# Expert blocks written out, routing reordered, down weights issued by SyncE, rows loaded four blocks at a time

## The edit

In `route`, ScalarE forms the next group's tanh before the shared expert instead of after it, and VectorE adds the shared expert's result of a group one group later, between `routing` and `slots`. In `experts`, all 320 blocks are written out and no loop is left; the expert numbers of a batch are loaded into 32 registers at once at the batch's start, on ScalarE and on TensorE, instead of 8 at a time. SyncE issues the down weights, eight experts to a transfer, between the first row loads, instead of ScalarE issuing four to a transfer at the stage's start. Row loads take four blocks instead of two; the ring of eight blocks stays.

```diff
-XR, XC = 8, 2
+XR, XC = 8, 4
 YR, YC = 8, 4
-CHUNK = 4
+CHUNK = 8
...
             for g in range(N_G):
                 if g + 1 < N_G:
                     copies(g + 1)
+                    sigmoids(g + 1)
                 shared(g)
-                if g + 1 < N_G:
-                    sigmoids(g + 1)
...
                 routing(g)
+                if g > 0:
+                    shared(g - 1)
                 slots(g)
                 order(g)
-                shared(g)
+            shared(N_G - 1)
...
-            for i in range(E_R):
-                step(i, i, None)
-            for b in range(2):
...
-            with eng.Fori(2, B) as b:
...
         def _(sp):
+            def load(i):
+                if i >= XR:
+                    sp.wait_ge(s_turn, i - XR + XC)
+                sp.dma_start(xs[:, i % XR:i % XR + XC],
+                             xs_dram[i * P:(i + XC) * P, :].rearrange("(a p) n -> p a n", p=P)
+                             ).then_inc(x_loaded[i % XR // XC], 16)
...
+            for i in range(0, BLOCKS, XC):
+                load(i)
+                e = i // XC * CHUNK
+                if e < E_R:
+                    sp.dma_start(down[:, e:e + CHUNK], ins["down_w"][e:e + CHUNK].rearrange("e p n -> p e n")
+                                 ).then_inc(down_loaded[e // CHUNK], 16)
+                if i % YC == 0 and i >= 3 * YC:
+                    store(i - 3 * YC)
...
         def _(act):
-            for e in range(0, E_R, CHUNK):
-                act.dma_start(down[:, e:e + CHUNK], ins["down_w"][e:e + CHUNK].rearrange("e p n -> p e n")
-                              ).then_inc(down_loaded[e // CHUNK], 16)
...
+            for i in range(BLOCKS):
+                if i >= E_R:
+                    u = (i - E_R) % BODY
+                    if u == 0:
+                        act.load(experts_now, kept.table[0:1, 2 + i - E_R:2 + i - E_R + BODY])
+                        chosen = [act.snap(r, min_val=0, max_val=E_R - 1) for r in experts_now]
+                    if i >= E_R + 4:
                         act.wait_ge(s_up, i - 3)
...
         def _(pe):
...
+            for i in range(BLOCKS):
+                pe.wait_ge(x_loaded[i % XR // XC], i // XR * 16 + 16)
+                if i >= 2:
                     pe.wait_ge(s_xt, i - 1)
...
+                if i >= 1:
+                    project(i - 1)
+                if i >= 2:
+                    back(i - 2)
```

More of the change, by code:

```diff
@@ L1114, in experts, with batch_of @@
         added, out_stored, asked = sem("added"), sem("out_stored"), sem("asked")
-        def loop(eng, step, head=None):
-            for i in range(E_R):
-                step(i, i, None)
-            for b in range(2):
[L1121 to L1124, removed]
-            with eng.Fori(2, B) as b:
[L1126 to L1137, removed]
+        def batch_of(i):
+            return (i - E_R) // BODY if i >= E_R else None
         block = ctx.enter_context(nc.Block())
@@ L1142, in _ @@
         def _(sp):
-            def load(i, u):
-                if later(i, XR):
+            def load(i):
+                if i >= XR:
                     sp.wait_ge(s_turn, i - XR + XC)
[L1146 to L1150, removed]
+                sp.dma_start(xs[:, i % XR:i % XR + XC],
+                             xs_dram[i * P:(i + XC) * P, :].rearrange("(a p) n -> p a n", p=P)
+                             ).then_inc(x_loaded[i % XR // XC], 16)
@@ L1151, in store @@
+            def store(i):
                 for parity in range(2):
-                    sp.wait_ge(s_y[parity], turn_of(u, b, 2) + YC // 2)
-                sp.dma_start(y_dram[bass.ds(i * P, YC * P), :].rearrange("(a p) n -> p a n", p=P),
-                             y[:, u % YR:u % YR + YC]).then_inc(y_stored[u % YR // YC], 16)
+                    sp.wait_ge(s_y[parity], (i + YC) // 2)
+                sp.dma_start(y_dram[i * P:(i + YC) * P, :].rearrange("(a p) n -> p a n", p=P),
+                             y[:, i % YR:i % YR + YC]).then_inc(y_stored[i % YR // YC], 16)
@@ L1156, in finish @@
             def finish(b):
                 sp.wait_ge(added, (b + 1) * BODY)
[L1158 to L1166, removed]
+                sp.dma_start(out[b].rearrange("(t p) c -> p t c", p=P), pers.x1[:, b * GT:(b + 1) * GT]
+                             ).then_inc(out_stored, 16)
@@ new lines, in _ @@
+            for i in range(0, BLOCKS, XC):
[6 more added lines that the diff above has]
+                    store(i - 3 * YC)
+                b = batch_of(i)
+                if b is not None and b >= 2 and (i - E_R) % BODY == LAG + 12:
@@ L1167, in step @@
                     finish(b - 2)
-            loop(sp, step)
             for i in range(BLOCKS - 3 * YC, BLOCKS, YC):
-                store(i, i, None)
+                store(i)
             finish(B - 2)
@@ L1177, in _, with keep @@
         def _(act):
-            for e in range(0, E_R, CHUNK):
-                act.dma_start(down[:, e:e + CHUNK], ins["down_w"][e:e + CHUNK].rearrange("e p n -> p e n")
-                              ).then_inc(down_loaded[e // CHUNK], 16)
[L1182 to L1190, removed]
-                act.wait_ge(s_dn, i + 1)
[L1192 to L1200, removed]
+            experts_now = [act.alloc_register(f"expert_{k}") for k in range(BODY)]
+            chosen = []
+            def keep(i):
+                act.wait_ge(s_dn, i + 1)
+                if i >= YR:
+                    act.wait_ge(y_stored[i % YR // YC], i // YR * 16)
+                act.activation(y[:, i % YR], ps_y[:, i % 2, 0:D], ACT.Copy).then_inc(s_y[0], 1)
+            for i in range(BLOCKS):
[5 more added lines that the diff above has]
+                    if i >= E_R + 4:
                         act.wait_ge(s_up, i - 3)
@@ L1204, in step, with project @@
                 act.wait_ge(s_turn, i + 1)
-                if later(i, 2):
+                if i >= 2:
                     act.wait_ge(s_up, i - 1)
[L1207 to L1212, removed]
+                act.activation(x_t[:, i % 2], ps_x[:, i % 2, 0:D], ACT.Copy).then_inc(s_xt, 1)
+                if i >= 3 and i % 2:
+                    keep(i - 3)
+            keep(BLOCKS - 2)
         @block.tensor
         def _(pe):
[L1216 to L1224, removed]
+            experts_now = [pe.alloc_register(f"expert_{k}") for k in range(BODY)]
+            chosen = []
+            def project(i):
                 pe.wait_ge(s_xt, i + 1)
-                if n is not None:
+                if i >= E_R:
                     pe.wait_ge(s_now, i - E_R + 1)
-                if later(i, 2):
+                if i >= 2:
                     pe.wait_ge(s_relu, i - 1)
@@ L1231, in project @@
                     part = slice(c * P, (c + 1) * P)
-                    mm = pe.matmul(ps_h[:, u % 2, 0:P], up[:, i, part] if n is None else now_up[:, u % 4, part],
-                                   x_t[:, u % 2, part], start=(c == 0), stop=(c == C2 - 1))
+                    mm = pe.matmul(ps_h[:, i % 2, 0:P], up[:, i, part] if i < E_R else now_up[:, i % 4, part],
+                                   x_t[:, i % 2, part], start=(c == 0), stop=(c == C2 - 1))
                 mm.then_inc(s_up, 1)
-            def back(i, u, b, n):
-                pe.wait_ge(s_g, i + 1)
[L1238 to L1254, removed]
+            def back(i):
+                nonlocal chosen
+                if i < E_R:
+                    if i % CHUNK == 0:
+                        pe.wait_ge(down_loaded[i // CHUNK], 16)
+                    w = down[:, i]
+                else:
+                    u = (i - E_R) % BODY
+                    if u == 0:
+                        pe.load(experts_now, kept.table[0:1, 2 + i - E_R:2 + i - E_R + BODY])
+                        chosen = [pe.snap(r, min_val=0, max_val=E_R - 1) for r in experts_now]
+                    w = down[:, bass.ds(chosen[u], 1)].rearrange("p a n -> p (a n)")
+                pe.wait_ge(s_g, i + 1)
+                if i >= 2:
+                    pe.wait_ge(s_y[i % 2], i // 2)
+                pe.matmul(ps_y[:, i % 2, 0:D], act_g[:, i % 2], w, start=True, stop=True).then_inc(s_dn, 1)
@@ L1255, in step @@
+            for i in range(BLOCKS):
+                pe.wait_ge(x_loaded[i % XR // XC], i // XR * 16 + 16)
+                if i >= 2:
                     pe.wait_ge(s_xt, i - 1)
                 for c in range(C2):
-                    mm = pe.transpose(ps_x[:, u % 2, c * P:(c + 1) * P], xs[:, u % XR, c * P:(c + 1) * P], pers.ident[:])
+                    mm = pe.transpose(ps_x[:, i % 2, c * P:(c + 1) * P], xs[:, i % XR, c * P:(c + 1) * P], pers.ident[:])
                 mm.then_inc(s_turn, 1)
-                if later(i, 1):
-                    project(i - 1, u - 1, None if b is None or isinstance(i, int) and i == E_R else u + 1)
@@ L1261, in step @@
[L1261 to L1268, removed]
+                if i >= 1:
+                    project(i - 1)
+                if i >= 2:
```

(42 more changed lines are left out.)

## What the kernel has to compute

```python
x = x + tanh(g_xattn) * xattn(layernorm(x), ctx)      # 16 heads of 64
x = x + tanh(g_ffn) * ffn(layernorm(x))

def ffn(x):                       # T = 4096 tokens, H = 256
    scores = sigmoid(x @ router_w.T)                  # 64 experts
    # best 4 of 8 groups by the sum of their top 2 of (scores + bias),
    # then the best 8 experts in them; weights normalised, times 2.5
    combine = route(scores, correction_bias)
    acc = 0
    for e in range(64):
        acc += combine[:, e:e+1] * (relu2(x @ up_w[e]) @ down_w[e])   # 256 -> 128 -> 256
    return acc + relu2(x @ shared_up_w) @ shared_down_w               # 256 -> 512 -> 256
```

## Baseline

| | |
|---|---|
| median of 3 runs | 3114.87 us |
| profiled execution | 3116.45 us, span 3114.7 us |
| mean granted TensorE clock | 0.905 |
| TensorE matmul busy | 2504.7 us (80%) |
| VectorE busy | 2136.0 us (69%) |
| GpSimd busy | 1928.4 us (62%) |
| ScalarE busy | 1130.7 us (36%) |
| DMA | 299.00 MB, 96 GB/s over the span |

### One profiled run, no edit

One profiled execution on the slowest core, in us unless ns is written; L12 is line 12 of the kernel. 1 busy time (PEld: TensorE's weight loads), 2 busy tenths in 40 slices (PEclk: granted clock), 3 DMA queues, 4 the chain that ended last, 5 costly groups with the idle time before them and its releaser, 6 DMA issues. The chain is left out here.

```text
span 3114.7 us, 50240 instructions
## 1 busy us (share of the span) xinstructions
PE 2504.7 (80%) x13430; PEld 1522.6 (49%) x13431; DVE 2136.0 (69%) x4937; ACT 1130.7 (36%) x2592; POOL 1928.4 (62%) x2523
## 2 busy tenths in 40 slices
PE   4999999999999999999999999343443198777771
PEld 2555555555555555555555554232332186566661
DVE  5877777777787787787887888654554254655564
ACT  3444444444444444444444444010110044444440
POOL 3776776776776776776876877155465400444446
PEclk9999999999999999999999999576676599998885
DMA  6211111111111111111111111411111476676664
GB/s 235 66 66 44 66 66 44 66 66 44 66 65 44 66 55 54 66 45 64 56 54 66 44 65 37 125 78 76 63 80 80 145 225 182 204 218 204 208 210 138
DMA packets 209179, 299.00 MB, mean 96 GB/s; under 512 B 20898, under 2 KB 178531, under 8 KB 208867
## 3 DMA queue, kind: packets, MB, share of 16 engines
q1 hardware_dynamic: 172578, 222.56, 21.7%
q0 software_dynamic: 24576, 67.14, 6.5%
q10 hardware_dynamic: 11968, 8.66, 0.9%
HBM read 170.37 MB, written 127.93 MB: 96 GB/s over the span
## 5 line engine op out<-in xcount | busy, mean ns | idle before, releaser
L457 ACT ACTIVATE e<-scores 128x1024 f32<-128x1024 f32 x520 | 534.1, 1027 | 922.8 <-PE scores L363 922.8
L528 POOL TENSOR_SCALAR e<-e 128x1024 f32<-128x1024 f32 x520 | 697.9, 1342 | 48.9 <-ACT e L457 5.6
L623 DVE TENSOR_TENSOR e_sum<-e_sum,e 128x1024 f32<-128x1024 f32 x391 | 595.2, 1522 | 2.4 <-POOL e L528 2.3
L403 PE MATMUL ps_o<-e,v 128*64 128x512 f32 x2088 | 565.1, 620 | 0.4 <-POOL e L528 0.4
L363 PE MATMUL scores<-q_t,k_t 64*128 64x512 f32 x3120 | 503.5, 427 | 24.8 <-DVE affine L566 9.3
L375 PE MATMUL ps_kv<-w,ctx_t 128*128 128x256 f32 x3072 | 507.4, 302 | 7.6 <-DVE ctx_t L573 7.6
L375 PEld LDWEIGHTS ps_kv<-w,ctx_t 128*128 128x128 f32 x3072 | 401.1, 191 | 196.8 <-issue 183.2
L1321 POOL DMA_INDIRECT land<-results_in_blocks,index x256 | 243.7, 952 | 400.1 <-DVE x L1281 183.8
L363 PEld LDWEIGHTS scores<-q_t,k_t 64*128 64x128 f32 x3120 | 257.8, 185 | 404.4 <-issue 246.4
L522 POOL TENSOR_TENSOR k_rot<-rope_c,rope_s 128x64 f32<-128x64 f32 x513 | 164.5, 321 | 372.5 <-ACT e L457 371.1
L797 POOL DMA_INDIRECT rows_in_blocks<-f_x_nat,index x256 | 255.8, 999 | 208.3 <-DVE at L1039 132.7
(11 more groups left out here) (171 smaller groups left out, 3576.1 us busy)
## 6 DMA issues: line engine op xcount, KB each, us to landing
w<-w_pairs SPq DMA_DIRECT2D x65, 768.0 KB, 4.3
rows_in_blocks<-nothing SPq DMA_DIRECT2D x64, 640.0 KB, 4.7
x_nat<-rows_in_blocks SPq DMA_DIRECT2D x160, 256.0 KB
results_in_blocks<-y_rows SPq DMA_DIRECT2D x80, 512.0 KB
wo<-in_L_xattn_Wo SPq DMA_DIRECT2D x66, 128.0 KB, 4.2
x_nat<-in_ctx SPq DMA_DIRECT2D x64, 128.0 KB, 3.8
down_all<-in_L_ffn_down_w ACTq DMA_DIRECT2D x16, 512.0 KB, 8.9
w_pairs<-w_split SPq DMA_DIRECT2D x8, 768.0 KB, 7.5
```

The costliest lines, as they stand in the source:

```text
L403: mm = pe.matmul(ps_o[hh * DH:(hh + 1) * DH, :], v[:, buf, tile, hh * DH:(hh + 1) * DH], e[:, tile % 4, hh * N:(hh + 1) * N], start=(tile ...
L457: act.activation(e[:, c % 4], scores[:, c % 2], ACT.Exp, scale=SCALE).then_inc(s_exp, 1)
L528: pool.tensor_scalar(e[:, c % 4], e[:, c % 4], EXP_HI, EXP_LO, ALU.min, ALU.max).then_inc(s_clip, 1)
L623: dve.tensor_tensor(total, e[:, 0] if c == 2 else total, e[:, tile % 4], ALU.add).then_inc(s_sum, 1)
```

## A guess before measuring

Routing was taken as paced by VectorE's small instructions, experts by each block's round through TensorE, ScalarE and VectorE with DMA traffic. 35 + 12 + 48 + 7 = 102 us gave 3013, put at 3005 us for clock, range 2930 to 3065.

## On the chip

Change in run time: +1.1%.

The changed kernel takes 3157.69 us (median of 10 runs, 3149.24 to 3160.32), the kernel before 3120.69 us beside it: ratio 1.0113, interval 1.0094 to 1.0131. It is slower by about 36 us. The profiled executions span 3160.0 and 3114.7 us, a difference of 45.3 us, and the traces say where it arises.

The account below looks back on a forecast made before the run.

Parts of the forecast that it names:

- the expert numbers, loaded 32 at a time: Dynamic blocks: ScalarE's fetches cost 74.4 us; one load a batch pays its fixed part once; 7 us off the first two batches.
- Writing out the blocks: Dynamic blocks: the 192 looped blocks fall from 1.95 to 1.70 us each, cheaper fetches included, 48 us off.
- Routing: Routing stage: VectorE's 31 us wait at the shared expert's addition goes and part of the rank wait is filled, 35 us off.
- Start of the experts: Expert stage's start: first transpose waits 40.5 us for rows behind the down weights; interleaving them on SyncE takes 12 us off.
- The prediction's way to a slower kernel: Expert stage: late four-block loads and stores holding copies put 256 dynamic blocks at 2.2 us, about 3148 us; slower 0.05.

## Afterwards

### Why the prediction was wrong

The prediction was 3005 us, faster by 110 us; the kernel came out about 36 us slower. Sizes below that come from a ratio go with the 3120.69 us of the kernel before and assume that another chip changes both kernels alike, which was not shown.

- **Main cause: the expert numbers, loaded 32 at a time.** The prediction took ScalarE's 74.4 us of waiting at these loads, said that one load of 32 a batch pays its fixed part once instead of four times, and put it down as a gain; TensorE's own load was not in its sum. ScalarE's total did fall, from 95 to 68 us. But TensorE ran on for only about 2 us of ScalarE's load of 8.5 us and then stood idle for 6.64 us at the head of a batch; with loads of 8 numbers (2.98 us) its waits for ScalarE's copies had been 1.5 us on average. TensorE's own load came two blocks later, took 7.5 us (0.59 us for 8 numbers before) and left it idle for another 5.85 us. With fetches of 8 put back alone the ratio to the kernel before went from 1.0113 to 0.9927, about 58 us (by the length of a batch, 67.5 to 58.0 us, 76 us over eight). With row loads of two blocks in both, and on one chip, fetches of 8 took 3048.11 us and loads of 32 took 3141.6 us, 93 us more. With both loads of 32 kept and TensorE's moved under ScalarE's the ratio went to 0.9984, about 40 us: most of the loss was that they came one after the other. The step that failed summed an engine's time in loads instead of asking how long TensorE waits in one piece.

- **Writing out the blocks: not shown by itself.** The prediction gave it, with the cheaper fetches, 48 us. With fetches of 8 and two-block row loads put back, what is left of the change runs at ratio 0.9856, 45 us faster; 23 us of these are the routing (next point), so about 22 us, an estimate across two chips, are left for the written-out blocks together with the new issue of the down weights. No run separates these two.

- **Routing: right direction, too large.** The prediction took 35 us, the wait at the shared expert's addition and part of that for the ranks. The new order alone, in the kernel before, gave ratio 0.9927, 23 us. The wait for the ranks did go, from 35.0 to 0.9 us, but VectorE's waits moved: the one a step ahead of the ranks grew from 8.1 to 43.0 us, and at the addition 28.9 of 31 us stayed.

- **Start of the experts: 12 us expected, about none left, and the wait was misread.** The prediction saw the first transpose wait 40.5 us for its rows and took the down weights for what went ahead of them. In the kernel before that wait ended 3.3 us after the row loads were issued, at 2470.78 us; it was the end of the routing that the transpose waited for. What the weights cost came behind it: ScalarE issued sixteen transfers ahead of its first copy, and TensorE waited 19.20 us more for that copy (start, us; idle time in brackets):

```profile
2470.78 23.11 ACTq L1179 DMA_DIRECT2D down_all<-in_L_ffn_down_w  x16
...
2474.06 1.12 PE L1257 MATMUL ps_x<-ident,x_nat 128*128 128x128 f32 x4 [40.46 <-DMA x_nat<-rows_in_blocks]
...
2494.38 1.22 PE L1232 MATMUL ps_hid<-x_nat,up_all 128*128 128x128 f32 x4 [19.20 <-ACT x_nat L1207]
```

  From the first row load's issue to the first up projection the changed kernel takes 5.1 instead of 23.6 us, 18.5 us won. But its static blocks then took 95.7 instead of 77.8 us, with 32 us of the chain in copies that wait for stores. So nothing is left of that gain: the first dynamic batch begins 14 us earlier than before, and the last scatter of the routing had already started 14 us earlier. The Trainium skill, page "DMA: Bandwidth & Descriptors", section "Issuing engines are not separate DMA queues", states that issuing from several engines only saves the sequencer's time to start a transfer, usually small beside the transfer itself. The trace agrees: one of the sixteen issues took 1.44 us on average, where its 512 KB landed after 8.9 us (median). Small as one is, sixteen in a row held up ScalarE's first copy for 23.11 us.

- **The prediction's way to a slower kernel came near in time, by luck more than by its mechanism.** It named four-block row loads that land late and stores that hold up the copies, and 3148 us. The stores do hold up the copies, for the 32 us of the static chain, but it put 80 us on the two and they are a second, smaller cause: with fetches of 8 in place, two-block loads gave a further 0.7%, 22 us. Put back beside the loads of 32 they shortened the static blocks by 12 us, and the stage from its first up projection to the end by 10 us (697.9 to 688.2 us), while a batch stayed at 67.6 us against 67.5. The ratio, 1.0154, shows no gain there, but it was taken on another chip, where the kernel before is 26 us faster.

### What to carry to other kernels

A batch of small loads that costs less in sum can cost more in time: compare the length of one stall with the blocks of buffering that stand between it and the busiest engine, and split it if it is longer. Where two engines need the same long preparation, let both start it at the same point, so that the second stall lies under the first; here that alone was worth 1.3% by ratio. When several edits go in together, look for the one whose gain is in an engine that nobody waits for.

### What was not expected of the hardware

- Loading numbers from SBUF into registers does not scale alike on the two engines. On ScalarE 8 numbers took 2.98 us and 32 took 8.53 us (medians), so about 0.23 us for each further number, an estimate from these two. On TensorE's weight-load queue 8 took 0.59 us and 32 took 7.54 us two blocks into the batch, and 3.72 us at its first step. What sets TensorE's time was not tried.
- After such a stall TensorE runs slower for some blocks. In the changed kernel, behind idle pieces of 6.64 and 5.85 us, the granted clock was 0.50 from 2705 to 2708 us, the lower of its two levels (1.2 GHz), and 1.00 from 2711.5 to 2714 us, the upper one (2.4 GHz). In the chain of waits two transposes take 0.43 us in the first stretch and 0.22 us in the second:

```profile
2705.40 0.43 PE ps_x L1228 x2
...
2711.84 0.22 PE ps_x L1228 x2
```
